# Second attention's values out of the keys' product, and two moves at the end of the dense stage

## The chip, the cores and the metric

One Trainium2 chip, eight cores, one program on all of them. Cores 0 to 3 work on the first sequence and cores 4 to 7 on the second; in the second layer each core owns one tile of 128 rows. Nothing is exchanged between cores. The metric is the time of one execution in microseconds on the device, taken from the slowest core; the figure is a median over runs.

## The reference, cut to what matters

Two decoder layers, each attention, then a second product or cross-attention, then a feed-forward part, each with a residual sum and a layer norm. The change touches the end of the first layer (the feed-forward part with its layer norm) and the start of the second layer's attention, in which all 32 heads share one head of keys and one of values:

```python
# end of layer 0
x = _layernorm(x + _L0_ffn_ref(x, W_base, b_base, lora_A, ...), axis=-1)
# start of layer 1: hidden_states = x
q = (hidden_states @ Wq).reshape(b, s, NUM_HEADS, HEAD_DIM)
kv = hidden_states @ Wkv                      # Wkv is 1024 x 64
k, v = (kv[..., :HEAD_DIM], kv[..., HEAD_DIM:])
scores = jnp.einsum('bqhd,bkd->bhqk', q, k) * scale
attn = jax.nn.softmax(where(causal, scores + bias, -inf), axis=-1)
out = jnp.einsum('bhqk,bkd->bqhd', attn, v).reshape(b, s, h)
```

So every core needs keys and values of all 512 rows (1024 features in, 32 out for each), and queries of its own 128 rows.

## The kernel before, in words

The program has three stages, one after the other: attention of layer 0 (`stage_attention0`), the dense stage (`stage_dense`: projection, quantised product and feed-forward of layer 0, and the keys and values of layer 1), and all of layer 1 (`stage_layer1`). A stage is a block: its engines run their own instruction lists and meet only by semaphores, and at its end (`nc.clear_and_free_semaphores`, `nc.all_engine_barrier`, line 65) all engines meet. Nothing of the next stage is issued before, neither a product nor a load.

The dense stage works through twelve items in an order written out by hand, `SEQ`: `("proj", 0..3)`, `("quant", 0..3)` and `("ffn", 0..3)`, each a tile of 128 rows. Item n is computed by TensorE in two halves of 512 columns into `bank(n, 0)` and `bank(n, 1)` (banks 0 and 1 for even n, 2 and 3 for odd n), and then goes through the layer norm of class `Norm`: VectorE sums (L1066), statistics (L710, L716, L718), then GpSimd's reciprocal root (`pool_root`, L737), then VectorE's scaled rows (`dve_rows`, L726), which set semaphore `normed`. Then the rows are turned: TensorE transposes them in eight 128x128 blocks (`turn(n)`, L852) into two banks `tr`, ScalarE first saves the rows (L927, semaphore `saved`) and then copies the two banks out (L941, semaphore `t_lo`), and for the feed-forward items VectorE adds the core's own tile into `m.xoT` (L1023). For feed-forward items GpSimd also adds the rows into `m.xo` (L1112). The last item, n = 11 = `LAST`, is feed-forward tile 3; item 10 is feed-forward tile 2.

GpSimd's list is: for each n the root of item n, and after it what the rows of item n - 1 need (the sum of L1112, or the bias of L1108). After the last root come two sums, those of items 10 and 11.

After its twelve items TensorE computes keys and values of layer 1 from the turned rows `m.x3T`, tile by tile, in fp32. The weight `m.kvw` is 160 columns wide: the keys' 32 columns four times over (128), then the values' 32. Per tile there are two products of eight matmuls each: keys (L910) with the weights' 128 columns loaded into the array and the rows' 128 columns moving, which leaves the keys turned, four copies one below the other; and values (L913) with the rows loaded into the array and 32 columns moving, which leaves the values with rows on partitions. Ahead of tile 3 stands `turn(LAST)`. The results stay in PSUM in banks 0 and 1.

Layer 1 starts with TensorE's products of the queries (L1282, 64 matmuls in fp32, two halves), while ScalarE and VectorE split keys (L1438 and L70, `kS`) and values (L1439 and L70, `v_h`, `v_l`) out of PSUM into pairs of fp16. ScalarE and VectorE then split each half of the queries, and SyncE and GpSimd stack them into `qS` with DMAs (L1256, L1721). The first scores (L1307) wait for that.

Of the kernel before, what the change touches and what calls it, by code (L numbers as in the profile page):

```python
# [24 lines left out]
P = 128  # L25
# [7 lines left out]
G = 4  # L33
# [710 lines left out]
def stage_dense(nc, m, d):  # L744
    with ExitStack() as ctx:
# [38 lines left out]
        z_ready, z_turned, z_hi, z_lo = sem("z_ready"), sem("z_turned"), sem("z_hi"), sem("z_lo")  # L784
        turned, t_hi, clipped, t_lo = sem("turned"), sem("t_hi"), sem("clipped"), sem("t_lo")
        saved, biased, owned = sem("saved"), sem("biased"), sem("owned")
        own_turned = sem("own_turned")

        banks, tr, EXT, ZT = m.ps[0:4], m.ps[4:6], m.ps[6], m.ps[7]
        ROW = slice(2 * P, 2 * P + 1)  # L790
        bank = lambda n, h: banks[2 * (n % 2) + h]
        halves = lambda h: slice(h * HALF, (h + 1) * HALF)
# [14 lines left out]
        with nc.Block() as block:  # L807
# [27 lines left out]
            def _(pe):  # L835
# [19 lines left out]
                for n, (layer, t) in enumerate(SEQ):  # L855
# [39 lines left out]
                    if layer == "ffn":  # L895
                        pe.wait_ge(z_lo, t + 1)
                        for h in range(2):
# [2 lines left out]
                                               (bT_l if z == 1 else bT_h)[:, halves(h)], start=False, stop=(z == 2))  # L900
                            mm.then_inc(mm_ready, 1)

                pe.wait_ge(kv_in, 16)
                pe.wait_ge(evac, 2 * LAST)
                for t in range(TT):
                    if t == TT - 1:
                        turn(LAST)
                    pe.wait_ge(t_lo, 2 * AT["ffn", t] + 2)
                    for k in range(KT):
                        pe.matmul(bank(LAST - 1, 0)[:, t * P:(t + 1) * P], m.kvw[:, k, 0:P], m.x3T[:, t, k, :],  # L910
                                  start=(k == 0), stop=(k == KT - 1))
                    for k in range(KT):
                        pe.matmul(bank(LAST - 1, 1)[:, t * HD:(t + 1) * HD], m.x3T[:, t, k, :], m.kvw[:, k, P:P + HD],  # L913
                                  start=(k == 0), stop=(k == KT - 1))

            @block.scalar
            def _(act):
                def piece(n):
                    act.wait_ge(p_in[n % STAGING], 16 * (n // STAGING + 1))
                    act.activation(w_h[:, ORDER[n], :], p_st[:, n % STAGING, :], ACT.Copy, scale=WS).then_inc(p_hi, 1)  # L920

                def rows_turned(n):
                    layer, t = SEQ[n]
                    act.wait_ge(ln.normed, n + 1)
                    if layer == "ffn":

                        act.activation(m.x[:, t, :], ln.rows[:, n % 2, :], ACT.Copy, scale=sel[:, t:t + 1]).then_inc(saved, 1)  # L927
                    else:
                        act.activation(m.x[:, t, :], ln.rows[:, n % 2, :], ACT.Copy).then_inc(saved, 1)
                    for h in range(2):  # L930
                        act.wait_ge(turned, 2 * n + h + 1)
                        if layer == "proj":
                            wait(act, clipped, 2 * t - 1 + h)
                            act.activation(affine[:, h, :], tr[h][:, :], ACT.Identity, bias=m.q1_zp[:, 0:1],
                                           scale=m.q1_inv[:, 0:1]).then_inc(t_hi, 1)
                        else:
                            src = tr[h][:, :].rearrange("p (k t) -> p k t", k=4)
                            if layer == "quant":
                                act.activation(m.xT[:, t, 4 * h:4 * h + 4, 0, :], src, ACT.Copy).then_inc(t_hi, 1)
                            else:  # L940
                                act.activation(m.x3T[:, t, 4 * h:4 * h + 4, :], src, ACT.Copy).then_inc(t_lo, 1)  # L941

                for n, (layer, t) in enumerate(SEQ):
                    if n == COUNTS_AT:
                        act.wait_ge(set_step, 1)
                        act.activation(prior[:, :], prior[:, :], ACT.Ln).then_inc(ln_done, 1)
                    if n == EXPERTS_AT:
                        act.wait_ge(operands, 16 * 3)
                        act.activation(wx_h[:, :, :], wx, ACT.Copy, scale=WS).then_inc(x_hi, 1)
                        act.activation(bT_h[:, :], bT, ACT.Copy, scale=WS).then_inc(x_hi, 1)  # L950
                    for i in HI_AT.get(n, ()):
                        piece(i)
                    if layer == "ffn":
                        act.wait_ge(r_step, 5 * t + 2)
                        act.activation(e[:, :], logit[:, :], ACT.Exp, bias=nm[:, 0:1]).then_inc(r_exp, 1)
                    if n in MID:
                        rows_turned(MID[n])
                    if layer == "ffn":
                        act.wait_ge(z_turned, t + 1)
                        act.activation(zT_h[:, :], ZT[:, 0:P], ACT.Copy).then_inc(z_hi, 1)  # L960
                    if n in END:
                        rows_turned(END[n])
                rows_turned(LAST)

            @block.vector
            def _(dve):
# [117 lines left out]
            @block.gpsimd  # L1084
            def _(pool):
                def scaled_lo(out, src, hi, done):

                    pool.tensor_scalar(src, src, WS, 0.0, ALU.mult, ALU.add).then_inc(scaled, 1)
                    scales[0] += 1
                    pool.wait_ge(scaled, scales[0])  # L1090
                    pool.tensor_tensor(out, src, hi, ALU.subtract).then_inc(done, 1)

                def piece(n):
                    pool.wait_ge(p_hi, n + 1)
                    scaled_lo(w_l[:, ORDER[n], :], p_st[:, n % STAGING, :], w_h[:, ORDER[n], :], p_done)

                scales = [0]
                ln.pool_setup(pool)
                for n in range(LAST + 1):
                    ln.pool_root(pool, n)  # L1100

                    for layer, t in SEQ[n - 1:n] if n < LAST else SEQ[n - 1:n + 1]:
                        if layer != "proj":
                            pool.wait_ge(saved, AT[layer, t] + 1)
                        if layer == "quant":

                            pool.wait_ge(operands, 16 * 3)
                            pool.tensor_tensor(m.x[:, t, :], m.x[:, t, :], bb[:, :], ALU.add).then_inc(biased, 1)  # L1108
                        if layer == "ffn" and t:

                            wait(pool, owned, t - 1)
                            pool.tensor_tensor(m.xo[:, :], m.x[:, 0, :] if t == 1 else m.xo[:, :], m.x[:, t, :], ALU.add)\  # L1112
                                .then_inc(owned, 1)
                    if n == EXPERTS_AT - 1:
                        scaled_lo(bT_l[:, :], bT, bT_h[:, :], x_lo)
                    for i in LO_AT.get(n, ()):
                        piece(i)
                    if n == EXPERTS_AT - 2:

                        pool.wait_ge(x_hi, 2)  # L1120
                        scaled_lo(wx_l[:, :, :], wx, wx_h[:, :, :], x_lo)
# [5 lines left out]
def stage_layer1(nc, m, d, out):  # L1127
    with ExitStack() as ctx:
# [59 lines left out]

        SC, WO, PT, OB, CB = m.ps[0:2], m.ps[2:4], m.ps[4:6], m.ps[6:8], m.ps[7]
        YT = slice(P, 2 * P)  # L1190
        XQ, XK, XSC, TR = (m.ps[0], m.ps[1], m.ps[6]), m.ps[2:4], m.ps[4:6], m.ps[4:6]
        XQ_AT = (slice(0, 4), slice(4, 7), slice(7, 8))
        XPT, XV = m.ps[0:2], (m.ps[2:4], m.ps[6:8])
# [3 lines left out]

        BY = [f"w_xq{k // 2}" for k in range(KT)] + ["w_xk"] * KT + ["ctxT"] * KT + ["ctx_rows"] * (KT - 2) + ["ctx_end"] * 2
        b_in, c_in, ident_done = sem("b_in"), sem("c_in"), sem("ident_done")
        q_ready, kvq_hi, kvq_lo = (sem(n) for n in ("q_ready", "kvq_hi", "kvq_lo"))  # L1200
        q_stacked, q_stacked_lo = ([sem(f"{n}{h}") for h in range(2)] for n in ("q_stacked", "q_stacked_lo"))
        bias_done, pool_waited = sem("bias_done"), sem("pool_waited")
        s_ready, waited, biased, exp_done = sem("s_ready"), sem("waited"), sem("biased"), sem("exp_done")
# [38 lines left out]
        with nc.Block() as block:  # L1242
# [35 lines left out]
            def _(pe):  # L1278
# [6 lines left out]
                def three_passes(out, lhs, rhs, rows=None):  # L1285
# [5 lines left out]
                        mm = pe.matmul(out, lhs(k, int(z == 2)), rhs(k, int(z == 1)), start=(i == 0), stop=(i == 3 * KT - 1))  # L1291
                    return mm

                for g in range(NG):
                    mm = product(WO[g // 4][:, g % 4 * P:(g % 4 + 1) * P], lambda k: s1[:, k, g * P:(g + 1) * P],
                                 lambda k: m.xoT[:, k, :])
# [132 lines left out]
            def _(act):  # L1429
# [5 lines left out]
                            wait_low(act, n - 2)  # L1435
                        act.activation(part(n, 0), f32_row(n), ACT.Copy, scale=WS if n < W_ROWS else 1.0).then_inc(row_hi, 1)  # L1436

                act.activation(kS[:, :], SC[0][0:STACK, :], ACT.Copy).then_inc(kvq_hi, 1)  # L1438
                act.activation(v_h[:, :, :], SC[1][:, 0:TT * HD].rearrange("p (t n) -> p t n", t=TT), ACT.Copy).then_inc(kvq_hi, 1)  # L1439
                rows_hi(0, 2)  # L1440
                for h in range(2):
                    act.wait_ge(q_ready, h + 1)
# [70 lines left out]
            def _(dve):  # L1513
# [9 lines left out]
                def rows_lo(first, end):  # L1523
# [5 lines left out]
                dve.tensor_copy(ident_b[:, :], m.ident[:, :]).then_inc(ident_done, 1)  # L1529
                dve.wait_ge(kvq_hi, 1)  # L1530
                lo = slice(HD, 2 * HD)
                split_lo(dve, kS[lo, :], SC[0][lo, :], 1.0, kS[lo, :]).then_inc(kvq_lo, 1)
                dve.wait_ge(kvq_hi, 2)
                split_lo(dve, v_l[:, :, :], SC[1][:, 0:TT * HD].rearrange("p (t n) -> p t n", t=TT), 1.0, v_h[:, :, :])\
                    .then_inc(kvq_lo, 1)
                rows_lo(0, 2)
                for h in range(2):
                    dve.wait_ge(kvq_hi, 3 + h)
# [209 lines left out]
def program(nc, d, out):  # L1748
    with ExitStack() as ctx:
# [10 lines left out]
        m.s1 = sb("s1", [P, KT, C], F32)  # L1760
        parts = m.s1[:, :, :].rearrange("p k n -> p (k n)").bitcast(F16).rearrange("p (z k n) -> p z k n", z=2, k=KT)
        m.s1h, m.s1l = parts[:, 0], parts[:, 1]
        m.kvw = sb("kvw", [P, KT, P + HD], F32)
        m.rel, m.slopes = sb("rel", [P, T], F32), sb("slopes", [P, NH], F32)
        with ExitStack() as layer0:
            sb0 = lambda n, s, t: layer0.enter_context(nc.sbuf_tensor(n, s, t))
# [93 lines left out]
```

## Time and profile before

| what | us |
|---|---|
| median of 3 runs | 648.11 |
| lowest and highest run | 645.32, 656.61 |
| the profiled execution, device time | 646.84 |
| its span, first to last instruction of the slowest core (core 7) | 645.1 |
| spans of the eight cores | 628.4 to 645.1 |

The span is what the trace shows; 1.74 us of the execution's own time lie around it. Times in the trace are counted from the span's start. A matmul in fp32 leaves two records on TensorE, and so do its weights; a transpose leaves one. PE is the matmul side of TensorE, PEld its weight loads, DVE VectorE, ACT ScalarE, POOL GpSimd. The end of a matmul is modelled; the start is measured.

### The profile page before, as it was taken

The numbers are of one execution on the slowest core, as the hardware profiler recorded it, in microseconds if no ns is written. First come the engines' busy times: TensorE is split into PE (matmuls) and PEld (weight loads), VectorE is DVE, ScalarE is ACT, GpSimd is POOL, SyncE is SP. The second block draws the span as 40 slices with busy tenths as digits, with TensorE's granted clock in tenths as the row PEclk, the third lists the DMA queues.
The fourth block names the chain that finished last, engine by engine and source line by source line (L and its number), as shares of the span: only waits on it lengthen the run. The fifth ranks groups of instructions, "written<-read, shape, count | busy, mean of one in ns | idle before, by whom it ended". The sixth has DMA issues, their size and how long they took to land. (4 is left out here: it accounts for less than half of the span.)

```text
span 645.1 us, 13632 instructions; the slowest of 8 cores (628.4 to 645.1 us)
## 1 busy us (share of the span) xinstructions
PE 554.8 (86%) x5128; PEld 355.8 (55%) x5128; DVE 447.5 (69%) x1079; ACT 338.2 (52%) x790; POOL 270.5 (42%) x316
## 2 busy tenths in 40 slices
PE   3769999999999999999988879999987988788642
PEld 1335666666666666666533435555885665785220
DVE  3556868787778687868556887888336887785554
ACT  4346676676767675657416322113135985656030
POOL 0365646566647464230009751223315871225120
PEclk9888999999999999999979879999989999689965
DMA  8842313121322500000025350000058870558300
GB/s 241 237 148 83 116 50 116 50 83 58 107 60 72 201 2 2 3 1 2 1 109 193 123 227 35 2 1 2 1 205 279 218 279 26 237 196 187 76 0 33
DMA packets 17073, 65.46 MB, mean 101 GB/s; under 512 B 4080, under 2 KB 5488, under 8 KB 15472
## 3 DMA queue, kind: packets, MB, share of 16 engines
q1 hardware_dynamic: 16464, 61.19, 28.7%
q0 software_dynamic: 544, 3.41, 2.6%
q8 instruction: 41, 0.67, 0.4%
q14 instruction: 24, 0.20, 0.1%
HBM read 66.42 MB, written 0.52 MB: 104 GB/s over the span
## 5 line engine op out<-in xcount | busy, mean ns | idle before, releaser
L279 PE MATMUL bank<-a_w_h,xT 128*128 128x384 f16 x512 | 149.5, 337 | 15.7 <-DVE a_w_l L70 10.0
L482 ACT ACTIVATE a_probsT_h<-bank 128x512 f16<-128x512 f32 (+3 forms) x128 | 55.8, 436 | 62.3 <-PE bank L330 61.6
L279 PE MATMUL bank<-a_w_l,xT 128*128 128x384 f16 x256 | 86.2, 337 | 0.0
L279 PEld LDWEIGHTS bank<-a_w_h,xT 128*128 128x128 f16 x512 | 52.4, 102 | 48.8 <-DVE a_w_l L70 11.8
L476 ACT ACTIVATE a_probs<-a_probs,a_nmax 128x512 f32<-128x512 f32 (+3 forms) x128 | 72.1, 563 | 8.5 <-DVE a_nmax L521 8.1
L521 DVE CUSTOM_DVE_ANT_0 a_probs<-bank,a_bias 128x512 f32<-128x512 f32 (+3 forms) x128 | 57.3, 483 | 21.8 <-PE bank L320 20.4
L656 POOL TENSOR_TENSOR a_t<-a_qk,a_cos 128x256 f32<-128x256 f32 x32 | 24.5, 765 | 106.2 <-ACT a_qk L444 86.8
L70 DVE SCALAR_TENSOR_TENSOR a_probsT_l<-bank,a_probsT_h 128x512 f16<-128x512 f32 (+3 forms) x128 | 61.4, 481 | 7.4 <-ACT a_probsT_h L482 6.5
L330 PE MATMUL bank<-ident,a_probs 128*128 128x128 f32 x320 | 60.0, 286 | 1.2 <-DVE a_probsT_l L70 1.2
L330 PEld LDWEIGHTS bank<-ident,a_probs 128*128 128x128 f32 x320 | 36.3, 140 | 19.6 <-ACT a_probs L476 8.6
L254 PE MATMUL bank<-a_v_h,a_probsT_h 128*128 128x32 f16 x320 | 37.6, 178 | 5.5 <-DVE yT_l L70 5.4
L647 POOL TENSOR_TENSOR a_w_l<-a_w_st,a_w_h 128x768 f16<-128x768 f32 x24 | 40.1, 1671 | 2.0
L840 PE MATMUL bank<-de_w_h,xT 128*128 128x512 f16 x128 | 39.4, 379 | 0.0
L255 PE MATMUL bank<-a_v_l,a_probsT_h 128*128 128x32 f16 x320 | 37.0, 176 | 0.0
L256 PE MATMUL bank<-a_v_h,a_probsT_l 128*128 128x32 f16 x320 | 37.0, 176 | 0.0
L737 POOL TENSOR_TENSOR de_rstd<-de_ve,de_half 128x1 f32<-128x1 f32 x12 | 6.6, 550 | 70.5 <-DVE de_ve L718 70.5
L254 PEld LDWEIGHTS bank<-a_v_h,a_probsT_h 128*128 128x128 f16 x320 | 29.6, 100 | 8.9 <-DVE yT_l L70 8.5
L840 PE MATMUL bank<-s,yT_h 128*128 128x512 f16 x100 | 30.9, 392 | 3.8 <-DVE de_sums L1066 2.0
L279 PEld LDWEIGHTS bank<-a_w_l,xT 128*128 128x128 f16 x256 | 25.5, 100 | 10.2 <-issue 1.5
L660 POOL TENSOR_TENSOR a_t<-a_qk,a_sin 128x128 f32<-128x128 f32 x64 | 30.7, 501 | 0.0
L438 ACT ACTIVATE a_w_h<-a_w_st 128x768 f16<-128x768 f32 x32 | 26.7, 837 | 6.3 <-DMA a_w_st<-in_w_attn 6.3
L255 PEld LDWEIGHTS bank<-a_v_l,a_probsT_h 128*128 128x128 f16 x320 | 27.1, 97 | 1.3
(311 smaller groups left out, 1529.3 us busy)
## 6 DMA issues: line engine op xcount, KB each, us to landing
a_w_st<-in_w_attn SPq DMA_DIRECT2D x32, 384.0 KB, 3.4
de_p_st<-in_w_base SPq DMA_DIRECT2D x8, 512.0 KB, 4.3
s<-in_w_q SPq DMA_DIRECT2D x1, 4096.0 KB, 14.5
l_s<-in_w_xq SPq DMA_DIRECT2D x4, 1024.0 KB, 9.1
l_s<-in_w_o SPq DMA_DIRECT2D x1, 4096.0 KB, 16.7
s<-in_w_xk SPq DMA_DIRECT2D x1, 4096.0 KB, 28.3
l_s<-in_ctxT SPq DMA_DIRECT2D x1, 4096.0 KB, 12.6
l_s<-in_ctx_rows SPq DMA_DIRECT2D x1, 3072.0 KB, 10.8
```

The lines of the kernel that those rows point to most:

```text
L70: return eng.scalar_tensor_tensor(out=out, in0=src, scalar=scale, in1=hi, op0=ALU.mult, op1=ALU.subtract)
L254: pe.matmul(out, lh, rh, start=start, stop=False)
L255: pe.matmul(out, lh, rl, start=False, stop=False)
L256: return pe.matmul(out, ll, rh, start=False, stop=stop)
L279: mm = pe.matmul(LIN[i % 2][:, 0:QKV], m.xT[:, i, k, int(p == 2), :], (w_l if p == 1 else w_h)[:, lg % 2, k, :], start=(n == 0), stop=(n = ...
L330: mm = pe.transpose(PT[u % 2][:, c * P:(c + 1) * P], probs[:, u % RING, c * P:(c + 1) * P], m.ident[:, :])
L476: act.activation(probs[:, u % RING, 0:n], probs[:, u % RING, 0:n], ACT.Exp, bias=nmax[:, u % RING:u % RING + 1], scale=-1.0, accum_out=tot ...
L482: act.activation(pT_h[:, u % 4, 0:n], PT[u % 2][:, 0:n], ACT.Copy).then_inc(pt_hi, 1)
L521: dve.tensor_tensor_reduce(probs[:, u % RING, 0:n], SC[u % 2][:, 0:n], bias[:, T - n:T], -1.0, BIG, ALU.add, ALU.min, nmax[:, u % RING:u % ...
L647: pool.tensor_tensor(w_l[:, lg % 2, at, :], w_st[:, at, :], w_h[:, lg % 2, at, :], ALU.subtract).then_inc(w_lo, 1)
L660: pool.tensor_tensor(o2[:, :, :, z * h:(z + 1) * h], src[:, :, :, (1 - z) * h:(2 - z) * h], sn, ALU.mult).then_inc(rope_part, 1)
L840: mm = pe.matmul(bank(n, h)[:, :], lhs(k, int(z == 2)), (rhs_l if z == 1 else rhs_h)[:, k, halves(h)], start=(i == 0), stop=(last and i == ...
```

## The change

Three things are done.

1. The weight `kvw` shrinks to 128 columns: the keys' 32 columns three times and the values' 32 below them. One product per tile (eight matmuls) gives keys and values turned. It goes to `KV[t % 2]` (bank 0 or bank 6), ScalarE copies it to a new SBUF tile `m.kvT`, and TensorE transposes it into bank 1, where columns 96 to 128 of each tile are the values with rows on partitions. The transposes of tiles 0 to 2 stand behind the products of tiles 1 to 3; that of tile 3 is the first instruction of layer 1's TensorE list. Layer 1 reads keys from `m.kvT` instead of PSUM, and values from bank 1 with a stride.
2. `turn(LAST)` moves from ahead of tile 3's products to behind tile 1's. ScalarE's list has the copies of tiles 0 and 1 ahead of `rows_turned(LAST)` and those of tiles 2 and 3 behind.
3. GpSimd's sum of item 10 moves from behind the root of item 11 to ahead of it.

```diff
-        own_turned = sem("own_turned")
+        own_turned, kvt_ready, kvt_done = sem("own_turned"), sem("kvt_ready"), sem("kvt_done")
+        KV, VALUES = (m.ps[0], EXT), m.ps[1]
...
+                def keys_values(t):
+                    pe.wait_ge(t_lo, 2 * AT["ffn", t] + 2)
+                    wait(pe, kvt_done, t - 1)
+                    for k in range(KT):
+                        mm = pe.matmul(KV[t % 2][:, 0:P], m.kvw[:, k, :], m.x3T[:, t, k, :], start=(k == 0), stop=(k == KT - 1))
+                    mm.then_inc(kvt_ready, 1)
+
+                def turn_values(t):
+                    pe.wait_ge(kvt_done, t + 1)
+                    pe.transpose(VALUES[:, t * P:(t + 1) * P], m.kvT[:, t * P:(t + 1) * P], m.ident[:, :])
+
                 pe.wait_ge(kv_in, 16)
                 pe.wait_ge(evac, 2 * LAST)
                 for t in range(TT):
-                    if t == TT - 1:
+                    keys_values(t)
+                    if t:
+                        turn_values(t - 1)
+                    if t == 1:
                         turn(LAST)
-                    pe.wait_ge(t_lo, 2 * AT["ffn", t] + 2)
-                    for k in range(KT):
-                        pe.matmul(bank(LAST - 1, 0)[:, t * P:(t + 1) * P], m.kvw[:, k, 0:P], m.x3T[:, t, k, :],
-                                  start=(k == 0), stop=(k == KT - 1))
-                    for k in range(KT):
-                        pe.matmul(bank(LAST - 1, 1)[:, t * HD:(t + 1) * HD], m.x3T[:, t, k, :], m.kvw[:, k, P:P + HD],
-                                  start=(k == 0), stop=(k == KT - 1))
...
+                def keys_values(t):
+                    act.wait_ge(kvt_ready, t + 1)
+                    act.activation(m.kvT[:, t * P:(t + 1) * P], KV[t % 2][:, 0:P], ACT.Copy).then_inc(kvt_done, 1)
...
+                keys_values(0)
+                keys_values(1)
                 rows_turned(LAST)
+                keys_values(2)
+                keys_values(3)
...
                 for n in range(LAST + 1):
+                    if n == LAST:
+                        rows_saved(*SEQ[n - 1])
                     ln.pool_root(pool, n)
-                    for layer, t in SEQ[n - 1:n] if n < LAST else SEQ[n - 1:n + 1]:
...
+                    if n:
+                        if n == LAST:
+                            rows_saved(*SEQ[n])
+                        else:
+                            rows_saved(*SEQ[n - 1])
...
+        values = SC[1][:, :].rearrange("p (t n) -> p t n", t=TT)[:, :, STACK:]
...
+                pe.transpose(SC[1][:, (TT - 1) * P:], m.kvT[:, (TT - 1) * P:], m.ident[:, :]).then_inc(v_turned, 1)
                 for g in range(NG):
...
-                act.activation(kS[:, :], SC[0][0:STACK, :], ACT.Copy).then_inc(kvq_hi, 1)
-                act.activation(v_h[:, :, :], SC[1][:, 0:TT * HD].rearrange("p (t n) -> p t n", t=TT), ACT.Copy).then_inc(kvq_hi, 1)
+                act.activation(kS[:, :], m.kvT[0:STACK, :], ACT.Copy).then_inc(kvq_hi, 1)
+                act.wait_ge(v_turned, 1)
+                act.activation(v_h[:, :, :], values, ACT.Copy).then_inc(kvq_hi, 1)
...
-                split_lo(dve, kS[lo, :], SC[0][lo, :], 1.0, kS[lo, :]).then_inc(kvq_lo, 1)
+                split_lo(dve, kS[lo, :], m.kvT[lo, :], 1.0, kS[lo, :]).then_inc(kvq_lo, 1)
...
-        m.kvw = sb("kvw", [P, KT, P + HD], F32)
+        m.kvw, m.kvT = sb("kvw", [P, KT, P], F32), sb("kvT", [P, T], F32)
...
-        "w_kv": rows(np.concatenate([wkv[:, :HD]] * G + [wkv[:, HD:]], axis=1)),
+        "w_kv": rows(np.concatenate([wkv[:, :HD]] * (G - 1) + [wkv[:, HD:]], axis=1)),
```

`rows_saved(layer, t)` holds the body of GpSimd's old inner loop unchanged: for a feed-forward item it waits for `saved`, and adds the rows into `m.xo` (L1112).

## Rows read from the trace of the kernel before

**Rows 1.** The page: the span, and busy time of each engine

```profile
span 645.1 us, 13632 instructions; the slowest of 8 cores (628.4 to 645.1 us)
...
PE 554.8 (86%) x5128; PEld 355.8 (55%) x5128; DVE 447.5 (69%) x1079; ACT 338.2 (52%) x790; POOL 270.5 (42%) x316
```

**Rows 2.** The waits between 455 and 495 us: waiting engine, releaser, us, times, longest

```profile
POOL l_half L730 <- POOLq L65: 7.5, 1, 7.5
...
ACT l_kS L1438 <- PEq L65: 4.7, 1, 4.7
...
DVE l_nmagic L1528 <- PEq L65: 3.8, 1, 3.8
```

**Rows 3.** The timeline of TensorE, core 7: start, us, engine, line, xcount, [idle before]

```profile
455.83 1.97 PEld L910 LDWEIGHTS bank<-xT,kvw 128*128 128x128 f32 x16
...
457.72 1.87 PEld L913 LDWEIGHTS bank<-kvw,xT 128*128 128x128 f32 x16
...
459.50 1.87 PEld L910 LDWEIGHTS bank<-xT,kvw 128*128 128x128 f32 x16
...
466.57 0.94 PEld L852 LDWEIGHTS bank<-ident,de_rows 128*128 128x128 f32 x8
...
468.49 1.86 PEld L910 LDWEIGHTS bank<-xT,kvw 128*128 128x128 f32 x16 [0.98 <-ACT xT L941]
...
470.38 1.87 PE L913 MATMUL bank<-kvw,xT 128*128 128x32 f32 x16
...
473.20 16.16 PE L1282 MATMUL bank<-xoT,s 128*128 128x128 f32 x128 [0.95 <-PEq L65]
```

**Rows 4.** The timeline of VectorE and GpSimd around two layer norms, core 7

```profile
433.34 0.81 DVE L726 TENSOR_SCALAR de_rows<-de_sums,de_mv,de_rstd 128x1024 f32<-128x1024 f32 x1 [0.66 <-POOL de_rstd L737]
...
458.66 0.55 POOL L737 TENSOR_TENSOR de_rstd<-de_ve,de_half 128x1 f32<-128x1 f32 x1 [12.03 <-DVE de_ve L718]
459.18 2.35 POOL L1112 TENSOR_TENSOR xo<-xo,x 128x1024 f32<-128x1024 f32 x1
459.25 2.84 DVE L726 TENSOR_SCALAR de_rows<-de_sums,de_mv,de_rstd 128x1024 f32<-128x1024 f32 x1 [0.66 <-POOL de_rstd L737]
```

**Rows 5.** The timeline of ScalarE, core 7: rows saved, turned rows copied, a 128x128 copy

```profile
447.71 1.14 ACT L927 ACTIVATE x<-de_rows,de_sel 128x1024 f32<-128x1024 f32 x1
448.75 1.06 ACT L941 ACTIVATE xT<-bank 128x512 f32<-128x512 f32 x2
454.08 0.28 ACT L960 ACTIVATE de_zT_h<-bank 128x128 f16<-128x128 f32 x1 [4.26 <-PE bank L892]
462.12 1.15 ACT L927 ACTIVATE x<-de_rows,de_sel 128x1024 f32<-128x1024 f32 x1 [7.76 <-DVE de_rows L726]
```

**Rows 6.** The timeline of VectorE and GpSimd: own rows added, beside a sum and alone

```profile
435.90 2.36 POOL L1112 TENSOR_TENSOR xo<-x 128x1024 f32<-128x1024 f32 x1 [2.60 <-ACT x L927]
...
436.33 3.14 DVE L1023 SCALAR_TENSOR_TENSOR xoT<-xT,de_sel,xoT 128x512 f32<-128x512 f32 x2 [0.55 <-ACT xT L941]
...
467.98 1.41 DVE L1023 SCALAR_TENSOR_TENSOR xoT<-xT,de_sel,xoT 128x512 f32<-128x512 f32 x2 [5.90 <-ACT xT L941]
```

**Rows 7.** The start of layer 1, core 7: keys' low part, rows' split, first scores

```profile
473.81 0.68 DVE L70 SCALAR_TENSOR_TENSOR l_kS<-bank,l_kS 32x512 f16<-32x512 f32 x1 [0.35 <-ACT l_kS L1438]
...
480.25 2.36 DVE L70 SCALAR_TENSOR_TENSOR xT<-l_s,xT 128x1024 f16<-128x1024 f32 x2 [5.43 <-ACT xT L1436]
...
491.21 0.59 PE L1307 MATMUL bank<-l_kS,l_qS 96*128 96x512 f16 x2 [1.85 <-DMA l_qS<-l_qT_h]
```

**Rows 8.** The windows of core 7: busy us (x) of PE, PEld, DVE, ACT, POOL; clock; DMA; GB/s

```profile
474.00:476.00 2.00, 2.00 (x12) 2.00 (x11) 0.78 (x2) 0.00 (x0) 2.00 (x4) 0.50 0.24 61
...
554.00:556.00 2.00, 2.00 (x21) 2.00 (x20) 2.00 (x2) 2.00 (x3) 0.00 (x0) 0.50 0.99 426
```

**Rows 9.** The timeline of TensorE on core 3, tile 3's keys

```profile
466.25 3.68 PE L910 MATMUL bank<-xT,kvw 128*128 128x128 f32 x16 [0.74 <-ACT xT L941]
```

**Rows 10.** The timeline of TensorE on core 4: the queries' products and the first scores

```profile
468.65 14.53 PE L1282 MATMUL bank<-xoT,s 128*128 128x128 f32 x128 [0.95 <-PEq L65]
...
486.63 0.59 PE L1307 MATMUL bank<-l_kS,l_qS 96*128 96x512 f16 x2 [3.45 <-DMA l_qS<-l_qT_h]
```

More of the change, by code:

```diff
@@ L1098, in _, with rows_saved @@
                 ln.pool_setup(pool)
+                def rows_saved(layer, t):
+                    if layer != "proj":
+                        pool.wait_ge(saved, AT[layer, t] + 1)
+                    if layer == "quant":
+                        pool.wait_ge(operands, 16 * 3)
+                        pool.tensor_tensor(m.x[:, t, :], m.x[:, t, :], bb[:, :], ALU.add).then_inc(biased, 1)
+                    if layer == "ffn" and t:
+                        wait(pool, owned, t - 1)
+                        pool.tensor_tensor(m.xo[:, :], m.x[:, 0, :] if t == 1 else m.xo[:, :], m.x[:, t, :], ALU.add)\
+                            .then_inc(owned, 1)
                 for n in range(LAST + 1):
+                    if n == LAST:
+                        rows_saved(*SEQ[n - 1])
                     ln.pool_root(pool, n)
-                    for layer, t in SEQ[n - 1:n] if n < LAST else SEQ[n - 1:n + 1]:
[L1103 to L1113, printed above, removed]
+                    if n:
[3 more added lines that the diff above has]
+                            rows_saved(*SEQ[n - 1])
                     if n == EXPERTS_AT - 1:
@@ L1199, in stage_layer1 @@
         b_in, c_in, ident_done = sem("b_in"), sem("c_in"), sem("ident_done")
-        q_ready, kvq_hi, kvq_lo = (sem(n) for n in ("q_ready", "kvq_hi", "kvq_lo"))
+        q_ready, kvq_hi, kvq_lo, v_turned = (sem(n) for n in ("q_ready", "kvq_hi", "kvq_lo", "v_turned"))
         q_stacked, q_stacked_lo = ([sem(f"{n}{h}") for h in range(2)] for n in ("q_stacked", "q_stacked_lo"))
@@ L1531, in _ @@
                 lo = slice(HD, 2 * HD)
-                split_lo(dve, kS[lo, :], SC[0][lo, :], 1.0, kS[lo, :]).then_inc(kvq_lo, 1)
+                split_lo(dve, kS[lo, :], m.kvT[lo, :], 1.0, kS[lo, :]).then_inc(kvq_lo, 1)
                 dve.wait_ge(kvq_hi, 2)
-                split_lo(dve, v_l[:, :, :], SC[1][:, 0:TT * HD].rearrange("p (t n) -> p t n", t=TT), 1.0, v_h[:, :, :])\
-                    .then_inc(kvq_lo, 1)
+                split_lo(dve, v_l[:, :, :], values, 1.0, v_h[:, :, :]).then_inc(kvq_lo, 1)
                 rows_lo(0, 2)
```

## The prediction

> **What bounds the kernel now.** I read the page first: TensorE is busy 86% of a span of 645.1 us, no other engine over 69% [rows 1]. That is an average; what this change is worth is read where the dense stage ends. So next the waits from 455 to 495 us. ScalarE, VectorE and GpSimd end them together, released by TensorE's queue at the stage's barrier, after 4.7, 3.8 and 7.5 us idle [rows 2]: the stage ends with TensorE. Third, TensorE's own timeline [rows 3]. Eight matmuls of a keys' product load from 457.72 back 1.89 us (the first, from 455.83) and 1.79 in the steady run; a values' product lasts 459.50 − 457.72 = 1.78. So a tile costs 3.57 us. Two such tiles more follow before 466.57, where the last rows are turned (0.94), then 0.98 us of waiting for ScalarE's copy, then tile 3. The last matmul ends at 470.38 + 1.87 = 472.25, and layer 1's first stands at 473.20: 0.95 us of boundary. Everything later, loads included, is issued behind that barrier. What the boundary moves, the end moves, unless something named below takes it back.
>
> Last, VectorE and GpSimd beside it [rows 4]. The last norm's root is done at 459.18, and the scaled rows take 2.84 us from 459.25, while GpSimd's sum runs (459.18 to 461.53). The same instruction at 433.34, with GpSimd idle (it next starts at 435.90 after 2.60 idle [rows 6]), took 0.81.
>
> **The change, part by part.**
>
> *Values from the keys' product.* Four values' products go: 4 x 1.79 = 7.16 us of TensorE, all on the path. The keys' product keeps its 128 columns, so its 1.79. Three transposes come into the stage and one into layer 1, 0.94 / 8 = 0.12 each [rows 3]. One of the three lies beside ScalarE's last copy (below), so 2 x 0.12 + 0.12 = 0.36 on the path. No transpose should wait: each stands a product (1.79) behind its own, and ScalarE's copy of 128x128 takes 0.28 [rows 5]. Without that cover each transpose would cost some 0.3 more.
>
> The Trainium skill ("TensorE: Matmul & The Clock Gate", Part 1) says that successive matmuls start in proportion to the moving columns, with a floor of about 25 ns. As an estimate by that page, the values' 64 records with 32 moving columns cost 64 x 25 ns = 1.6 us, and the change's gain falls to 1.3 us. The trace disagrees: they take as long as the keys', each spaced by a weight load of 128x128 in fp32. The measurement decides.
>
> *Last rows turned behind tile 1.* The 0.98 us wait for ScalarE's copy gets cover: tile 2's product stands there now. In exchange TensorE can come too early for the rows, and that wait is new. Queued behind it are tiles 2 and 3.
>
> *GpSimd's sum ahead of the root.* It waits for rows that ScalarE saved at 447.71 + 1.14 = 448.85 [rows 5], so it ends by 448.85 + 2.4 = 451.3, and the root's operand comes at 458.6 (GpSimd waited 12.03 us for it [rows 4]). The root isn't late; 7 us of slack. The sum meets VectorE's own-row adds of item 10 there; they may take 3.14 instead of 1.41 [rows 6], in an idle stretch of VectorE. The scaled rows lose their neighbour: between 0.81 and 2.84, and I take 0.81, since GpSimd is idle as at 433.34. Rows ready at 459.25 + 0.81 = 460.06.
>
> *The new order, walked* on core 7, by weight loads: tile 0 from 455.83 to 457.72; tile 1 to 459.50; transpose to 459.62; wait for the rows until 460.10 (0.48 idle); turn to 461.04; tile 2 to 462.83; transpose to 462.95; tile 3. Is tile 3 there? ScalarE saves from 460.10 and copies 1.04 later for 1.06 [rows 5], so it is done at 462.20: 0.75 us of slack. Tile 3's loads end at 464.74, its last matmul some 0.25 later at 464.98, and then ScalarE copies until 465.30, which now ends the stage. The others: GpSimd's last sum waits for the saved rows at 461.25 and ends by 463.65, as it takes 2.35. VectorE's last adds start near 461.75 beside that sum, so 3.14 rather than 1.41: 464.89. That is 0.4 under ScalarE; if they take longer they set the end, at their own price.
>
> With 0.95 of boundary layer 1's first transpose stands at 466.25 and the queries' products at 466.36, where they stood at 473.20: **6.84 us** earlier. As a sum: 7.16 + 0.98 gone; 0.36 transposes, 0.48 idle, and 0.46 for ScalarE's copy at the end with rounding come in its place.
>
> *Layer 1.* Keys' split now reads SBUF. VectorE did it in 0.68 from 473.81 and is idle 5.43 us before 480.25 [rows 7]; GpSimd's bias products run beside it, so it may be held up by up to 2 us (bounds: 0, and the 2.03 that a neighbour cost the scaled rows), inside that idle time. The first scores stand 18 us later and wait for the stacked queries. The values' strided read has as many elements as before. I take zero for all of it. The weight's load has 128 columns for 160 and ended long before; its cost is zero, and no DMA is moved past another.
>
> The profiled execution took 646.84, so 640.0 for it; the median of the runs shown stands 1.27 higher, at 648.11, and less 6.84 that is **641.3**.
>
> **The rivals.**
>
> A. *The rows stay slow.* If GpSimd isn't what stretches the scaled rows, they are ready at 462.09, TensorE waits 2.5 us, and all behind is 2.03 later: gain 4.8, time 643.3. Against: one pair of rows differs only in that neighbour [rows 4].
>
> B. *Clock, small.* At 474 to 476 the granted clock is 0.50 (1.2 GHz), just behind the boundary gap of 0.95 [rows 8]. The queries' products take 16.16 there; on core 4, where no such fall came, 14.53 [rows 10]. One fall costs 1.63. On core 3 one came already in tile 3's keys, 3.68 long for 2.05 on the others, after the 0.74 to 0.98 of waiting ahead of it [rows 3, 9]. The new order has no such wait there but one of 0.48 ahead of the turn, and a boundary gap of some 1.3. One fall more: 642.9. One fewer: 639.7.
>
> C. *Clock, large: the slower side.* The place is TensorE from the wait at 459.6 to the queries' end. If the short products between two gaps don't bring it back, all work behind 460.1 runs at 1.2 GHz: 4.75 + 14.53 = 19.3 us more, less the 1.63 already in, is 17.7, and the time is 641.3 + 17.7 = 659.0. It decides from 13.7 us at half clock on (2 x 6.84). For: at 554 to 556 the clock was 0.50 with TensorE busy throughout [rows 8]. Against: every gap of about 1 us in this stretch cost 1.63 or nothing. The Trainium skill (same page and part) holds that throttled is the default and activity releases it; by that rule added gaps work against this change, and this is how.
>
> D. *The gain is taken back.* The first scores wait 1.85 us on core 7 and 3.45 on core 4 for the DMAs that stack the queries [rows 7, 10]. If their landing hung on other cores' traffic and not on their issue, a part up to all of 6.84 would go there: 641.3 to 648.1. Against: they are issued behind the queries' first half, which moves, and the loads beside them are issued at the barrier, which moves too, on all eight cores alike.
>
> E. *VectorE ends the stage* in the adds beside the sum. It decides from 0.4 us more than forecast on; if they only start when the sum is over and each takes as long as both beside one did (3.14), they end at 463.65 + 3.14 = 466.8, and the time is 1.5 more: 642.8.
>
> **How the numbers follow.** Forecast 0.62 (own range 638.5 to 644: one fall either way, and a microsecond for the walk); A 0.10, B 0.12, C 0.03, D 0.09, E 0.04. All but C lie between 639 and 648. The known runs scatter from 645.32 to 656.61 around one median, so the range goes wider above than below: 637 to 648.5. Within 2% of 648.11 is 635.1 to 661.1, and 2% is about what a measurement of this kernel tells from no change. Faster by over 2% would need twice the gain: 0.04. Slower by over 2% is C and a bad median together: 0.02. Within: 0.94.
>
> **What would show it.** No L913-like product; 16 records of keys' weights per tile; last scaled rows near 0.8 us with GpSimd's sum ten us ahead of the root; TensorE idle about half a microsecond ahead of the turn, none ahead of tiles 2 and 3 or a transpose; the stage ended by ScalarE's last copy; first keys' matmul to first queries' matmul 10.3 us where 473.20 - 456.04 = 17.2 were (a load leads its matmul by some 0.2). It is wrong if that distance is over 12, or if it is 10.3 and the first scores' wait has grown.

## The result and the profile after

The changed kernel takes 0.9882 of the time of the one before, with a 95% interval of 0.9846 to 0.9918: 1.2% faster, some 7.7 us of 648 (5.3 to 10.0 at the interval's ends). The plain medians of eleven runs of each, 647.83 and 648.24 us, hardly differ, because in six of the changed kernel's runs some cores had a lower granted clock throughout, and the ratio leaves such runs out of both kernels. The profiled execution took 636.98 us where the one before took 646.84.

The page, its span and busy times, which answer to [rows 1]. Every core spans less than 636 us; before, three spanned 643.9 to 645.1:

```profile
span 635.2 us, 13511 instructions; the slowest of 8 cores (626.0 to 635.2 us)
...
PE 545.7 (86%) x5061; PEld 346.6 (55%) x5068; DVE 449.4 (71%) x1079; ACT 338.6 (53%) x794; POOL 270.7 (43%) x316
```

The timeline of the changed kernel's slowest core (core 0), TensorE alone, from the first keys' product to the queries'. These answer to [rows 3]:

```profile
455.09 3.76 PEld L909 LDWEIGHTS bank<-xT,kvw 128*128 128x128 f32 x32
455.31 3.73 PE L909 MATMUL bank<-xT,kvw 128*128 128x128 f32 x32
...
458.88 0.27 PE L914 MATMUL bank<-ident,kvT 128*128 128x128 f32 x1
...
459.38 0.86 PEld L853 LDWEIGHTS bank<-ident,de_rows 128*128 128x128 f32 x8 [0.47 <-DVE de_rows L726]
...
460.21 1.86 PEld L909 LDWEIGHTS bank<-xT,kvw 128*128 128x128 f32 x16
...
462.10 1.87 PEld L909 LDWEIGHTS bank<-xT,kvw 128*128 128x128 f32 x16
...
465.46 0.30 PE L1319 MATMUL bank<-ident,kvT 128*128 128x128 f32 x1 [1.20 <-PEq L65]
...
465.60 14.46 PE L1307 MATMUL bank<-xoT,s 128*128 128x128 f32 x128
```

The reader sees two products back to back, one wait of 0.47 us for the scaled rows, and no other wait up to the boundary. From the first keys' matmul to the first queries' matmul are 465.60 − 455.31 = 10.29 us.

The other engines of the same stretch, which answer to [rows 4 to 6]:

```profile
457.93 0.55 POOL L737 TENSOR_TENSOR de_rstd<-de_ve,de_half 128x1 f32<-128x1 f32 x1 [7.39 <-DVE de_ve L718]
458.51 0.81 DVE L726 TENSOR_SCALAR de_rows<-de_sums,de_mv,de_rstd 128x1024 f32<-128x1024 f32 x1 [0.66 <-POOL de_rstd L737]
...
459.36 1.15 ACT L936 ACTIVATE x<-de_rows,de_sel 128x1024 f32<-128x1024 f32 x1
...
460.42 1.06 ACT L950 ACTIVATE xT<-bank 128x512 f32<-128x512 f32 x2
460.59 2.35 POOL L1127 TENSOR_TENSOR xo<-xo,x 128x1024 f32<-128x1024 f32 x1 [2.11 <-ACT x L936]
461.03 3.13 DVE L1040 SCALAR_TENSOR_TENSOR xoT<-xT,de_sel,xoT 128x512 f32<-128x512 f32 x2 [1.70 <-ACT xT L950]
...
464.20 0.28 ACT L954 ACTIVATE kvT<-bank 128x128 f32<-128x128 f32 x1 [1.62 <-PE bank L909]
```

The scaled rows take 0.81. VectorE's adds end at 464.16, ScalarE's last copy at 464.48, and 0.98 later stands layer 1's first transpose.

Below is a table worked out from such timelines, the mean of eight cores of one profiled execution each. K is the start of the first keys' matmul, Q that of the first queries', S that of the first scores'. "Falls" counts cores on which the granted clock fell within the queries' products: there their first and last matmul start 15.5 to 15.9 us apart, elsewhere 14.1 to 14.3.

| kernel | K to Q | falls | Q to S | S to end |
|---|---|---|---|---|
| before | 17.36 | 7 of 8 | 17.41 | 152.3 |
| changed | 10.29 | 0 of 8 | 17.12 | 152.5 |
| e1, sum behind the root | 12.7 | 0 | 17.3 | 152.5 |
| e2, turn behind tile 2 | 10.8 | 0 | 17.6 | 153.3 |
| e3, only the sum ahead | 17.2 | 7 of 8 | 17.6 | 153.7 |
| e4, only the turn moved | 16.15 | 3 of 8 | 17.2 | 152.7 |
| e5, only the values | 12.0 | 0 | 17.2 | 151.8 |
| e6, queries' copy first | 10.3 | 0 | 17.44 | 153.9 |
| e7, values' products again | 16.7 | 3 of 8 | 17.3 | 155.4 |
| e8, the same 128 wide | 16.8 | 0 | 17.8 | 151.8 |
| e9, half the load late | 10.3 | 0 | 14.31 | 159.7 |
| e10, a quarter late | 10.3 | 0 | 14.41 | 154.2 |
| e11, half late, behind the projection | 10.3 | 0 | 14.30 | 155.5 |
| e12, a quarter late, load order alone | 10.3 | 0 | 14.87 | 151.8 |

The mean span fell from 637.98 to 630.79: 7.2 us, of which 17.36 − 10.29 = 7.07 lie between K and Q. Of the kernels e1 to e5, e7 and e8 only these distances are compared, not their times, since each ran once.

### The profile page after: what moved, and what is told of

It is laid out like the page before. It is cut to its first block and busy times, and to the rows that moved or that the text cites. A ratio compares the mean times of both kernels' runs of the same rounds, so it can differ in the third digit from the quotient of the medians.

```text
span 635.2 us, 13511 instructions; the slowest of 8 cores (626.0 to 635.2 us)
## 1 busy us (share of the span) xinstructions
PE 545.7 (86%) x5061; PEld 346.6 (55%) x5068; DVE 449.4 (71%) x1079; ACT 338.6 (53%) x794; POOL 270.7 (43%) x316
## 5 line engine op out<-in xcount | busy, mean ns | idle before, releaser
L279 PE MATMUL bank<-a_w_h,xT 128*128 128x384 f16 x512 | 150.0, 338 | 14.3 <-DVE a_w_l L70 9.5
L841 PE MATMUL bank<-s,yT_h 128*128 128x512 f16 x100 | 32.4, 408 | 5.2 <-DVE de_sums L1083 3.4
L279 PEld LDWEIGHTS bank<-a_w_l,xT 128*128 128x128 f16 x256 | 25.5, 100 | 10.3 <-issue 1.5
## 6 DMA issues: line engine op xcount, KB each, us to landing
s<-in_w_q SPq DMA_DIRECT2D x1, 4096.0 KB, 13.9
l_s<-in_w_xq SPq DMA_DIRECT2D x4, 1024.0 KB, 10.3
l_s<-in_w_o SPq DMA_DIRECT2D x1, 4096.0 KB, 17.2
l_s<-in_ctxT SPq DMA_DIRECT2D x1, 4096.0 KB, 15.9
```

What stands on the lines that cost most here:

```text
L279: mm = pe.matmul(LIN[i % 2][:, 0:QKV], m.xT[:, i, k, int(p == 2), :], (w_l if p == 1 else w_h)[:, lg % 2, k, :], start=(n == 0), stop=(n = ...
L841: mm = pe.matmul(bank(n, h)[:, :], lhs(k, int(z == 2)), (rhs_l if z == 1 else rhs_h)[:, k, halves(h)], start=(i == 0), stop=(last and i == ...
```

## The experiments

**e1, the sum behind the root.** The changed kernel without its third part:

```diff
-                    if n == LAST:
-                        rows_saved(*SEQ[n - 1])
                     ln.pool_root(pool, n)
                     if n:
+                        rows_saved(*SEQ[n - 1])
                         if n == LAST:
                             rows_saved(*SEQ[n])
-                        else:
-                            rows_saved(*SEQ[n - 1])
```

> The change without its third part: GpSimd's sum of item 10 stands behind the last root again. Measured is the distance from the first keys' matmul to the first queries' matmul, 17.16 before and 10.29 after. Theory (the sum beside them is what stretches the last scaled rows): the rows take 2.84 again, TensorE waits some 2.5 us ahead of the turn, the distance is 12.3. Rival (the rows are fast for another reason): rows 0.81, distance 10.3.

The timeline of e1's core 0, the sum, the scaled rows and the turn:

```profile
449.38 2.34 POOL L1127 TENSOR_TENSOR xo<-xo,x 128x1024 f32<-128x1024 f32 x1
...
449.45 2.82 DVE L726 TENSOR_SCALAR de_rows<-de_sums,de_mv,de_rstd 128x1024 f32<-128x1024 f32 x1 [0.66 <-POOL de_rstd L737]
...
452.32 0.86 PEld L853 LDWEIGHTS bank<-ident,de_rows 128*128 128x128 f32 x8 [2.48 <-DVE de_rows L726]
```

The rows take 2.82 again, TensorE waits 2.48, and the distance is 12.30 on six cores. The sum is what stretches the rows; rival A's price was right, its condition wrong. On two cores, 3 and 6, the distance is 13.9. On core 3 the reason is in tile 2's product, which stands behind the long wait and takes 3.31 instead of 1.95: a clock fall (granted clock 0.50 from 464 to 466), and 1.64 of distance, the price of the others.

```profile
462.05 1.09 PE L853 MATMUL bank<-ident,de_rows 128*128 128x128 f32 x8 [2.25 <-DVE de_rows L726]
462.98 3.31 PE L909 MATMUL bank<-xT,kvw 128*128 128x128 f32 x16
```

**e2, the turn behind tile 2.** The changed kernel with `if t == TT - 2` in place of `if t == 1` ahead of `turn(LAST)`.

> The change without its second part: the last rows are turned behind tile 2's product, ahead of tile 3's, as before. Theory: the rows are ready when TensorE gets there, but ScalarE's copy of them is not, ahead of tile 3; a wait of some 0.9 in place of the 0.26 ahead of the turn; distance 10.7. Rival (the turn's place is worth the whole 0.98 of its old wait): distance 11.3.

Core 0 of e2, tile 3's keys behind the turn:

```profile
453.95 1.04 PE L853 MATMUL bank<-ident,de_rows 128*128 128x128 f32 x8
455.72 2.05 PE L909 MATMUL bank<-xT,kvw 128*128 128x128 f32 x16 [0.74 <-ACT xT L950]
```

10.8: with the rows fast, the turn's place is worth 0.5 us. (The expectation speaks of 0.26 of waiting ahead of the turn in the changed kernel; its weight loads wait 0.47 there, its matmuls 0.23.)

**e3, only the sum ahead**, on the kernel before.

> The kernel before with the third part alone, the sum ahead of the last root. Theory: the rows get fast (0.81) and nobody is waiting for them, as the turn stands 4.5 us later; distance 17.16 as before, gain 0. Rival (a GpSimd free earlier lets the stage end earlier): distance under 17.0.

```profile
450.53 0.81 DVE L726 TENSOR_SCALAR de_rows<-de_sums,de_mv,de_rstd 128x1024 f32<-128x1024 f32 x1 [0.66 <-POOL de_rstd L737]
```

In core 0's timeline above the rows took 0.81, two microseconds less, and the distance stays at 17.2 on every core. By itself this part is worth nothing.

**e4, only the turn moved**, on the kernel before: `if t == TT - 2` in place of `if t == TT - 1`.

> The kernel before with the second part alone: the last rows turned behind tile 1's products, keys' and values' products both kept. Theory 1: the rows are there when TensorE comes, tile 2's products cover ScalarE's copy, the old wait of 0.98 is gone and nothing comes in its place; distance from the first keys' to the first queries' matmul 16.2. Theory 2 (values' products ahead of the boundary bring the fall of the clock): the queries' products last 16.2 on most cores, as in the kernel before (7 of 8) and with only the sum moved (7 of 8). Rival (the old wait of 0.98 ahead of tile 3 was what brought it): 14.5 on most.

16.15, so the 0.98 comes through. Of the clock neither side was right: three of eight cores, not most and not none.

**e5, only the values.** Both edits, e1's and e2's, at once.

> The first part alone: values from the keys' product, turn ahead of tile 3, sum behind the root. Theory: the turn waits 0.6 for slow rows (2.84), tile 3 waits 1.2 for ScalarE's copy; distance 11.65, so 5.5 of the 6.87 us come from this part alone. Rival (all of the four products' time comes through): distance 10.3.

12.0 rather than 11.65. The timeline of e5's core 1 shows why:

```profile
454.90 0.86 PEld L853 LDWEIGHTS bank<-ident,de_rows 128*128 128x128 f32 x8 [0.59 <-DVE de_rows L726]
...
456.55 3.12 DVE L1040 SCALAR_TENSOR_TENSOR xoT<-xT,de_sel,xoT 128x512 f32<-128x512 f32 x2 [1.70 <-ACT xT L950]
...
457.06 1.86 PEld L909 LDWEIGHTS bank<-xT,kvw 128*128 128x128 f32 x16 [1.30 <-ACT xT L950]
...
459.15 0.28 ACT L954 ACTIVATE kvT<-bank 128x128 f32<-128x128 f32 x1 [1.97 <-PE bank L909]
```

The two waits are there (0.59 and 1.30), and here VectorE's adds, next to GpSimd's sum, end last: at 459.67, ScalarE's copy at 459.43. That is rival E, 0.24 us of it; the changed kernel misses it by 0.32. The parts don't add up singly: 5.2 us alone for the values, 1.0 alone for the turn, none for the sum, 6.9 together.

**e7 and e8, products added back.** The first expectation is e7's, the second e8's; results of the added products are used nowhere.

```diff
                     mm.then_inc(kvt_ready, 1)
+                    for k in range(KT):    # e7; e8 with P columns of kvw and of ZT
+                        pe.matmul(ZT[:, 384:384 + HD], m.x3T[:, t, k, :], m.kvw[:, k, 3 * HD:P],
+                                  start=(k == 0), stop=(k == KT - 1))
```

> The changed kernel with four more products per run, as the kernel before had them: per tile eight matmuls with the rows in the array and the values' 32 columns moving, results unused. Measured: the distance of the first keys' to the first queries' matmul (10.29 without them), and how long the queries' products last (14.5 on all cores in the changed kernel, 16.2 on seven of eight before). Theory 1 (price of a values' product is its weight loads): each costs 1.79 on the path, except where it covers the 0.5 wait for the rows; distance 16.8 to 17.0. Theory 2 (the clock falls at the boundary because of the 32-column products ahead of it, not because of the gap): the queries' products last 16.2 again on most cores. Rival (the fall is chance, or the gap's doing): 14.5 as in the changed kernel.

> The same extra products with all 128 columns of the weight moving, results unused. Theory 1: the same distance, 16.8 to 17.0, since loads set the pace. Theory 2 (columns count): the queries' products last 14.5 on all cores. Rival (more work ahead of the boundary, of whatever width, brings the fall): 16.2 on most.

Core 2 of e7, then core 2 of e8: a keys' product, an added one, the boundary and the queries.

```profile
467.00 1.95 PE L909 MATMUL bank<-xT,kvw 128*128 128x128 f32 x16
468.78 1.87 PE L912 MATMUL bank<-kvw,xT 128*128 128x32 f32 x16
...
471.78 0.45 PE L1321 MATMUL bank<-ident,kvT 128*128 128x128 f32 x1 [0.98 <-PEq L65]
472.01 15.90 PE L1309 MATMUL bank<-xoT,s 128*128 128x128 f32 x128
```

```profile
466.97 1.95 PE L909 MATMUL bank<-xT,kvw 128*128 128x128 f32 x16
468.76 1.95 PE L912 MATMUL bank<-kvw,xT 128*128 128x128 f32 x16
...
471.80 0.30 PE L1321 MATMUL bank<-ident,kvT 128*128 128x128 f32 x1 [0.98 <-PEq L65]
471.94 14.46 PE L1309 MATMUL bank<-xoT,s 128*128 128x128 f32 x128
```

Price: 16.7 and 16.8, whatever the width; four products cost 4 x 1.79 = 7.16, of which 0.48 cover the wait for the rows and about 0.3 cover ScalarE's last copy, which took 0.28 (10.29 + 7.16 − 0.48 − 0.3 = 16.7). Theory 1 holds. Clock: three cores of eight with 32 columns, none with 128. Theory 2 said most and got three; this pair alone doesn't tell it from chance (more below).

**e6, the queries' copy first.** ScalarE's `rows_hi(0, 2)` and VectorE's `rows_lo(0, 2)` stand behind the copy and split of the queries' first half:

```diff
-                rows_hi(0, 2)
                 for h in range(2):
                     act.wait_ge(q_ready, h + 1)
...
-                        rows_hi(2, POOL_ROWS[0])
+                        rows_hi(0, POOL_ROWS[0])
```

> The changed kernel, with the queries' first half copied and split by ScalarE and VectorE ahead of the first two rows of the next weight instead of behind them. The queries' products last 14.5 us in the changed kernel (no fall of the clock), yet the first scores stand 17.1 us behind the first queries' matmul on the mean of the cores (17.4 before), so 1.3 of 1.6 us are lost. Theory (ScalarE's list holds them up: on core 6 the copy starts 1.4 us behind its half, on core 7 0.6): the distance falls by 0.6 to 1.4, to about 16.2, and the time to 0.998 of the changed kernel's. Rival (the DMAs that stack the queries land late through the traffic of the weight's load): the distance stays within 0.3 of 17.1.

Q to S is 17.44, not shorter; the ratio to the kernel before is 0.9878 (0.9833 to 0.9923), the changed kernel's. The theory that ScalarE's list holds the scores up is refuted.

**e9, half the load late.** e6, and:

```diff
+                load_xq(0, 2)                  # two of four pieces of in_w_xq
                 for h in range(2):
                     if h:
+                        load_xq(2, 4)
                         load(s2, "w_o1")
```

> As the one before, and of the 4 MB weight load at the start of layer 1 the second half is issued behind the first eight stacking DMAs instead of ahead of them. Theory (traffic holds the stacking up): the distance from the first queries' matmul to the first scores falls to 15.2, where the serial issue of eight DMAs (5.0 us) and one landing of about 2 us bound it; 2 us less than in the changed kernel, ratio to the kernel before about 0.985. Rival (issue and ScalarE's list are the bound, not traffic): the same as with the queries' copy alone.

Q to S is 14.3, under the 15.2 expected: the scores start as the queries' products end, so what held them up was the part of the load issued ahead of the stacking. Whether it does so by its traffic or by its place in the queue ahead of them, no run here separates. But the time is 0.9951 (0.9927 to 0.9975), worse than the changed kernel. S to end grew by 7.2. The place is in core 0's timeline, the first projection (L1366):

```profile
497.33 0.63 PE L1342 MATMUL bank<-ident,l_probs 128*128 128x128 f32 x4
...
504.64 2.04 PE L1366 MATMUL bank<-l_s,l_yT 128*128 128x512 f32 x2 [6.39 <-issue]
```

It waits for its own weight, which the DMA view shows landing 23.2 us behind its issue on this core, where the changed kernel has 17.2. So 2.8 us were gained ahead of the scores, and 7.2 lost behind them.

**e10, a quarter late.** e9 with `load_xq(0, 3)` first and `load_xq(3, 4)` behind the projection's weight.

> Half of the load behind the stacking brought the first scores to 14.3 us behind the first queries' matmul (17.1 in the changed kernel), but the first projection then waited 7.8 us for its own 4 MB weight, which landed 24.7 us behind its issue, and the stretch from first scores to the end grew from 152.5 to 159.7 us. Here three of the four pieces go first, then eight stacking DMAs, then the projection's weight, and the fourth piece behind it. Theory (the loads in front of the projection's weight are what it waits for, 1 MB costs some 2.4 us at 425 GB/s): no wait at the first projection, first scores at 15 to 16, first scores to end 152 to 154, ratio to the kernel before about 0.986. Rival (any earlier start of the scores only meets the projection's weight earlier): first scores to end grows by what the first scores gain, ratio 0.988.

0.9793 (0.9765 to 0.9822), faster than both kernels: Q to S 14.4, and 154.2 behind it. The distances of the one profiled execution explain only part of that: they leave 2.7 − 1.7 = 1.0 us on the mean, and the ratios differ by some 5.8; its time, 641.37, was the second longest of the five behind the median of 639.23.

**e11, half behind the projection.** e9 with `load_xq(2, 4)` behind the projection's weight, and `POOL_AT = (12, 16, 20, 24)`.

> As half of the load behind the stacking, but that half also behind the projection's weight, and the four rows that ScalarE and GpSimd split between the heads moved from heads 6, 12, 18, 24 to 12, 16, 20, 24, so that the first of them does not wait for its piece. Theory (as above): first scores at 14.3, no wait at the first projection, first scores to end 152 to 153, so 2.5 us less than the changed kernel: ratio to the kernel before about 0.984. Rival: as above, the gain is taken back within the heads, ratio 0.988.

0.9861 (0.9841 to 0.9882). Scores start at 14.3, but S to end is 155.5, not 152 to 153. Some 2 of those 3 us can be seen: on every core TensorE waits once more, 1.5 to 3.0 us (2.1 on the mean), for the stacked queries of the second half, which in this order are issued behind the projection's weight and the two late pieces. On core 0:

```profile
505.68 0.39 PE L1336 MATMUL bank<-l_kS,l_qS 96*128 96x512 f16 x1 [2.06 <-DMA l_qS<-l_qT_h]
```

The changed kernel has no such wait on any core. What the later rows' splits add I have not isolated.

**e12, the load order alone.** e10 without e6's reordering:

```diff
-                for n in range(4):
+                def load_xq(first, end):
+                    for n in range(first, end):
                         sp.dma_start(s3[:, 2 * n:2 * n + 2, :], ...)
+                load_xq(0, 3)
                 for h in range(2):
                     if h:
                         load(s2, "w_o1")
+                        load_xq(3, 4)
```

> The changed kernel with the load order alone: three of the four pieces of the 4 MB load, eight stacking DMAs, the projection's weight, the fourth piece; the queries' first half is copied behind the first rows' split again. Theory (the traffic in front of the stacking is the bound, ScalarE's list only where a piece lands late): the copy starts up to 0.6 later than with both edits, first scores at 14.4 to 15.3 behind the first queries' matmul, ratio to the kernel before 0.980. Rival (the queries' copy ahead is needed for it): first scores at 16 or more, ratio 0.986 or more.

0.9801 (0.9756 to 0.9845), Q to S 14.9: the load order alone is worth what e10 is, within the intervals. Its interval only just misses the changed kernel's (0.9845 against 0.9846); the distances make it 2.25 + 0.7, some 3 us, on the mean, where the ratios make it some 5. On core 0 the scores stand right behind the queries' products (14.46 long, then 0.09):

```profile
468.25 14.46 PE L1310 MATMUL bank<-xoT,s 128*128 128x128 f32 x128
482.80 0.59 PE L1336 MATMUL bank<-l_kS,l_qS 96*128 96x512 f16 x2
```

On core 0 of the changed kernel they stood behind a wait:

```profile
482.88 0.59 PE L1333 MATMUL bank<-l_kS,l_qS 96*128 96x512 f16 x2 [2.83 <-DMA l_qS<-l_qT_h]
```

## Why the prediction was right, and where it missed

- **The walk.** Forecast 6.84 us from K to Q, measured 17.16 − 10.29 = 6.87 on cores without a fall ahead of Q. Its terms: four values' products at 1.79 (e7, e8: confirmed, against the estimate from the moving columns), transposes without a wait of their own, 0.47 idle ahead of the turn for 0.48, scaled rows 0.81, last copy at the end of the stage, boundary 0.98 for 0.95. The adds beside the sum took 3.13, forecast 3.14.
- **Rival A** is refuted by e1 and e3. The Trainium skill ("SBUF — State Buffer", "SBUF: two separate sides") describes the ports that VectorE and GpSimd share as an exclusive lock, not a split bandwidth. The rows lie near that: in the kernel before and in e1 the scaled rows end 0.55 us behind the end of GpSimd's sum, and alone they need 0.81. At half speed beside the sum they would have taken some 1.6 and not 2.82; held up until its very end they would have ended 0.81 behind it, so the agreement is not exact.
- **Rival B, the clock.** I gave one fall more or one fewer 12%, as chance. It went one way on every core: no fall in the queries' products on any of eight, where seven of eight had had one. A longer boundary gap (1.20 for 0.95) did not bring it. This is the step that missed. The fall went with the 32-column products ahead of the boundary; see the last section. The price beside it, 639.7 for one fall fewer, missed too: it let all of the 1.63 through.
- **Rival D, the gain taken back.** I put it against the 6.84, and of that nothing was taken. But what the missing fall gave (1.63 on seven cores, 1.4 on the mean) mostly was: Q to S only went from 17.41 to 17.12. The wait for the stacking DMAs grew, on core 0 from 1.80 to 2.83. The prediction's last line named just this, a distance of 10.3 with a grown wait, as a sign that it is wrong. The sign was drawn too widely: the wait grew because the products ahead of it got shorter, and the distance from Q to S did not grow, so the 6.87 came through. e6 shows that ScalarE's list isn't the reason; e9, e10 and e12 show that the 4 MB load issued ahead of the stacking is.
- **Rival C** did not come about. **Rival E** is 0.32 us away in the changed kernel, and came in e5. (Its price in the prediction counts the 3.14 once. That is what the two adds took together, not each, as the wording has it.)
- **The time.** Forecast 641.3 on a median of 648.11, a ratio of 0.9895; measured 0.9882, and both lie within the interval. That interval is 4.7 us wide, so the time alone would not tell 6.84 from 8.5; the distance from K to Q does.

Open are the last microsecond of e11's tail, by what way the load ahead holds the stacking up, and what exactly makes the clock fall.

## What to carry to other kernels

A matmul in fp32 with 32 moving columns cost what one with 128 does (1.79 us for eight, in e7 and e8), where each needs new weights of 128x128: fold small outputs into a wide product, and turn them. Read the end of a stage as a walk over all engines: moving one instruction is worth its wait only up to the next engine's lateness, and edits that are worth 0, 1.0 and 5.2 us alone gave 6.9 together. Where small transfers sit on the path, look at what bulk load was issued ahead of them, and then at who waits for the bulk: in e9 the idea gained 2.8 us and lost 7.2 behind it, in e12 it gained and lost nothing.

## What was not expected of the hardware

The granted clock fell to 0.50 (1.2 GHz) in the queries' products on 7, 7, 3 and 3 of 8 cores in the four kernels with 32-column values' products ahead (before, e3, e4, e7), and on none of the 80 core traces of the ten others. The gap at the boundary was 0.95 and 0.98 where it fell, and 0.95 to 1.46 where it didn't; in e8, with the same gap as e7 and as much TensorE time ahead of it, it didn't. Between 7 and 3 of 8 stands the wait of 0.74 to 0.98 ahead of tile 3, present before and in e3 and gone in e4 and e7. By itself that wait did not bring a fall: e2 and e5 have it, without 32-column products, and have none in the queries' products. Falls without such products there are elsewhere: on two cores of e1, behind a wait of about 2.3 us. That is what TensorE did ahead of the falls; why it brings them is not shown, and three cores against none is a small sample. A second place is the start of the scores. There the clock fell on all eight cores of the changed kernel and on three of the kernel before (0, 3 and 4), so falls at the scores became more frequent while those in the queries' products went away. A price of that is not visible: S to end is 152.3 and 152.5. In e12, where half of the cores do not wait ahead of the scores, it fell on three. The windows of the kernel before on core 0, behind the boundary and at its first scores, and then those of the changed kernel in the queries' products and at its first scores:

```profile
472.00:474.00 2.00, 1.86 (x10) 1.89 (x11) 1.20 (x4) 0.76 (x2) 1.68 (x4) 0.60 0.00 0
474.00:476.00 2.00, 2.00 (x12) 2.00 (x12) 0.00 (x0) 0.00 (x0) 1.12 (x2) 0.54 0.76 246
...
492.00:494.00 2.00, 1.98 (x11) 1.46 (x11) 1.28 (x4) 2.00 (x8) 2.00 (x4) 0.72 0.72 279
494.00:496.00 2.00, 1.54 (x11) 1.01 (x10) 1.88 (x5) 1.82 (x5) 1.02 (x2) 0.50 0.78 278
```

```profile
466.00:468.00 2.00, 2.00 (x20) 2.00 (x20) 1.15 (x2) 0.23 (x2) 2.00 (x3) 1.00 0.24 49
...
484.00:486.00 2.00, 1.58 (x7) 1.09 (x8) 1.99 (x7) 1.83 (x5) 1.64 (x3) 0.75 0.98 328
486.00:488.00 2.00, 2.00 (x9) 1.25 (x8) 1.21 (x4) 2.00 (x6) 1.05 (x2) 0.50 0.85 344
```

Columns as in [rows 8]. Before, the clock is at 0.60 and 0.54 with TensorE on the queries' products, back at 1.00 from 476, and at 0.72 and 0.50 among the first scores, behind their wait of 1.80 us. In the changed kernel it is at 1.00 in the products, and at 0.75 and 0.50 among the first scores, behind their wait of 2.83.
